# One matmul for each maximum in the third layer, row sums turned by transposes, keys loaded from another queue

## The diff under test

The order of the six products is now (key part, query part) = (0,0), (1,0), (0,1), (2,0), (1,1), (0,2), the first three being the largest. The max jobs use the first 97 rows only: in the third layer the second three products are left out of the maxima (which are only subtracted ahead of the exponential), not out of the scores. "den" turns the whole output of the group by transposes in place of matmuls with a selecting matrix, and the reciprocal picks its columns. The keys of the second and fourth layer are loaded from GpSimd's queue when all eight splits have been stored, where SyncE's queue loaded half of them after four stores and half after eight.

```diff
+PRODUCTS = [(0, 0), (1, 0), (0, 1), (2, 0), (1, 1), (0, 2)]
...
+        def load_keys(eng, L, g):
+            dh, nsub, hpg = ATT[L]["dh"], ATT[L]["nsub"], ATT[L]["hpg"]
+            done = s_kt[g] if L in (1, 3) else s_ks[g]
+            for i, (part, _) in enumerate(PRODUCTS):
+                src = k_parts[part].rearrange("(h d) s -> d h s", d=dh)[:, g * hpg:(g + 1) * hpg, :]
+                r, sub = (i, 0) if nsub == 1 else (i % 3, i // 3)
+                eng.dma_start(KS[r * dh:(r + 1) * dh, 4 * g + sub:4 * g + 4:nsub, :], src).then_inc(done, 16)
...
         def next_keys():        # SyncE
                     for u in range(8):
                         store_key_parts(u)
-                        if L != 1 and u % 4 == 3:
-                            wait_landed(kd)
-                            load_keys(L + 1, u // 2 - 1)
-                            load_keys(L + 1, u // 2)
...
                 if L < 3:       # GpSimd
                     for u in range(8):
                         split_keys(u, staged.take("key")[0])
+                if L in (0, 2):
+                    for c in staged.landed["key"]:
+                        pool.wait_ge(c.sem, c.at())
+                    for g in range(NG):
+                        load_keys(pool, L + 1, g)
...
-                        dve.reciprocal(RD[:, 0:nd], PS[:, bank, 0:nd]).then_inc(s_sf, 1)
+                        sums = PS[:, bank, :].rearrange("p (a w) -> p a w", w=pw)[:, :, dh]
+                        dve.reciprocal(RD[:, 0:nd], sums).then_inc(s_sf, 1)
...
                     if job[0] == "max":
-                        for sub in range(nsub):
-                            rows = 97 if sub == 0 else 96
-                            s = slot_of(j) + sub
-                            ks0 = (g * hpg + j) * nsub + sub
-                            last = mm(PS[:, bank, 0:CK[c]], QS[g][0:rows, s, qt * P:(qt + 1) * P],
-                                      KS[0:rows, ks0, CKO[c]:CKO[c] + CK[c]], start=sub == 0, stop=sub == nsub - 1)
+                        last = mm(PS[:, bank, 0:CK[c]], QS[g][0:97, slot_of(j), qt * P:(qt + 1) * P],
+                                  KS[0:97, (g * hpg + j) * nsub, CKO[c]:CKO[c] + CK[c]], start=True, stop=True)
...
                     elif job[0] == "den":
                         for i in range(TPQ):
-                            last = mm(PS[:, bank, i * hpg:(i + 1) * hpg], OS[job[1] % 2][:, i * P:(i + 1) * P],
-                                      sel[:, 0:hpg], start=True, stop=True)
+                            last = pe.transpose(PS[:, bank, i * P:(i + 1) * P], OS[job[1] % 2][:, i * P:(i + 1) * P], ident[:])
```

More of the change, by code:

```diff
@@ L162, in build @@
         ident = sb("ident", [P, P])
-        sel16 = sb("sel16", [P, 4])
-        sel32 = sb("sel32", [P, 4])
         mask_u8 = sb("mask_u8", [P, NK], u8)
@@ L320, in build @@
         s_ks = [sem(f"s_ks{g}") for g in range(NG)]
+        s_kt = [sem(f"s_kt{g}") for g in range(NG)]
         s_ql = [sem(f"s_ql{i}") for i in range(4)]
@@ L452, in wait_landed @@
                         sp.wait_ge(c.sem, c.at())
[L454 to L462, removed]
             def load_queries(L, t, buf):
@@ L471, in load_queries @@
                 if a["nsub"] == 1:
-                    for row, part in enumerate([0, 0, 0, 1, 1, 2]):
+                    for row, (_, part) in enumerate(PRODUCTS):
                         src = q_parts[part].rearrange("(h d) t -> d h t", d=dh)[:, g * hpg:(g + 1) * hpg, cols]
@@ L519, in _ @@
             wait_landed(kd)
-            load_keys(0, 0)
-            load_keys(0, 1)
+            load_keys(sp, 0, 0)
+            load_keys(sp, 0, 1)
             for L in range(4):
@@ L535, in _ @@
                     wait_landed(kd)
-                    load_keys(0, 2)
-                    load_keys(0, 3)
+                    load_keys(sp, 0, 2)
+                    load_keys(sp, 0, 3)
                 store_max_rows(L, 0)
@@ L664, in _ @@
                     for g in range(NG):
-                        load_keys(2, g)
+                        load_keys(sp, 2, g)
                 else:
@@ L781, in _ @@
                                     base=0, pattern=[[-1, P]], channel_multiplier=1))
[L782 to L785, removed]
             fence(pool, fences)
@@ L1685, in _ @@
             kc, vc, qc = Count(s_kc), Count(s_vc), Count(s_qc)
-            ksc, ks, ql, mr = Count(s_ksc), [Count(s) for s in s_ks], [Count(s) for s in s_ql], Count(s_mr)
+            ksc, ql, mr = Count(s_ksc), [Count(s) for s in s_ql], Count(s_mr)
+            ks_queues = [[Count(s) for s in s_ks], [Count(s) for s in s_kt]]
             pr, use, cs, rx, os_, ot, sf, mx = Count(s_pr), Count(s_pr), Count(s_os), Count(s_rx), Count(s_os), Count(s_ot), Count(s_sf), Count(s_mx)
@@ L1775, in _ @@
                 pe.wait_ge(s_ksc, ksc.at())
+                ks = ks_queues[L % 2]
                 for g in range(NG):
-                    ks[g].step(6 * 16)
+                    ks_queues[L % 2][g].step(6 * 16)
                 for q in range(3):
@@ L1780, in _ @@
                 njob, pair, used, turned = [0], [0], [0], [0]
-                sel = sel16 if dh == 16 else sel32
                 def slot_of(j):
@@ L1793, in side @@
                             pe.wait_ge(s_ql[g], ql[g].at())
-                            pe.wait_ge(s_ks[g], ks[g].at())
+                            pe.wait_ge(ks[g].sem, ks[g].at())
                     elif job[0] == "turn_x" and job[2] == 0:
```

## The program it belongs to

```python
x, ctx_768: (1, 2048, 256), (1, 1601, 192)           # four layers, one after the other
q = (xn @ Wq + bq).reshape(T, H, dh); k, v from ctx  # H, dh: 16, 16; in the third layer 8, 32
att = softmax(q @ k.T * scale); x = x + (att @ v) @ Wo + bo
# then a mixture of experts: 16 (top 4) + shared, 8 (top 2), 8 (top 2), 16 (top 2) + shared
```

## Where the time went without the edit

| | |
|---|---|
| median of the runs | 4466.54 us |
| the profiled execution: time, span | 4481.04 us, 4479.3 us |
| TensorE busy | 4004.6 us, 89% |
| VectorE busy | 2650.2 us, 59% |
| ScalarE busy | 1937.9 us, 43% |
| GpSimd busy | 322.4 us, 7% |
| max matmuls (line 1826) | 4096, mean 347 ns |
| VectorE's reductions of them (line 1257) | 3584, mean 565 ns |
| TensorE's wait in the value projection for ScalarE (line 1736), first and third feed-forward stage | 21.0 us and 14.7 us, once each |

### Its profile

How to read it: one execution, slowest core, us unless ns; L and a number is a source line. 1 busy time by engine, 2 the same in 40 slices (tenths; PEclk the granted TensorE clock), 3 DMA queues, 4 the chain that set the end, 5 groups by cost and what they waited for, 6 DMA issues and landing times. The chain is left out here.

```text
span 4479.3 us, 60914 instructions
## 1 busy us (share of the span) xinstructions
PE 4004.6 (89%) x19174; PEld 1813.1 (40%) x19175; DVE 2650.2 (59%) x5801; ACT 1937.9 (43%) x2306; POOL 322.4 (7%) x588
## 2 busy tenths in 40 slices
PE   5999999799899999948993999998889999996894
PEld 2333333566333333335662343443532333333563
DVE  5888785445788888532224555443258887874122
ACT  1567667222166766712331334333103666763110
POOL 2100000200010000040002100000101000000202
PEclk8999999799699999958996999999697999997997
DMA  6000000400000000052104000000400000001145
GB/s 126 25 16 13 13 9 2 82 19 19 24 26 16 10 13 9 1 198 95 32 29 104 26 15 12 12 8 19 66 20 27 20 11 13 10 4 67 61 143 106
DMA packets 131861, 170.58 MB, mean 38 GB/s; under 512 B 30840, under 2 KB 111936, under 8 KB 129539
## 3 DMA queue, kind: packets, MB, share of 16 engines
q1 hardware_dynamic: 121986, 136.07, 11.7%
q0 software_dynamic: 9600, 31.04, 2.4%
HBM read 114.12 MB, written 54.66 MB: 38 GB/s over the span
## 5 line engine op out<-in xcount | busy, mean ns | idle before, releaser
L1257 DVE TENSOR_REDUCE mx<-ps 128x1 f32<-128x400 f32 (+1 forms) x3584 | 1809.0, 565 | 491.1 <-PE ps L1826 482.5
L986 ACT ACTIVATE probs<-ps,zero_col 128x1024 f32<-128x1024 f32 (+1 forms) x1040 | 1113.3, 1111 | 889.5 <-PE ps L1863 889.4
L1826 PE MATMUL ps<-k_stack,q_stack 97*128 97x400 bf16 (+3 forms) x4096 | 1219.5, 347 | 74.5 <-issue 34.8
L1863 PE MATMUL ps<-q_stack,k_stack 100*128 100x512 bf16 (+2 forms) x3328 | 1081.6, 382 | 4.0 <-ACT probs L986 4.0
L1877 PE MATMUL ps<-probs,v 128*32 128x512 f32 (+2 forms) x5824 | 891.9, 607 | 0.2 <-ACT probs L986 0.2
L1826 PEld LDWEIGHTS ps<-k_stack,q_stack 97*128 97x128 bf16 (+1 forms) x4096 | 343.9, 98 | 1173.7 <-DVE mx L1257 712.3
L986 ACT ACTIVATE probs<-ps,mask_col 128x1024 f32<-128x1024 f32 (+1 forms) x416 | 441.0, 1110 | 259.6 <-PE ps L1863 259.6
L1863 PEld LDWEIGHTS ps<-q_stack,k_stack 100*128 100x128 bf16 (+2 forms) x3328 | 324.7, 100 | 315.7 <-ACT probs L986 55.8
L1532 DVE SCALAR_TENSOR_TENSOR x_res<-ps,comb,x_res 128x256 f32<-128x256 f32 x336 | 148.3, 482 | 175.7 <-PE ps L2027 168.6
L1877 PEld LDWEIGHTS ps<-probs,v 128*32 128x32 f32 (+2 forms) x5824 | 140.0, 111 | 228.4 <-issue 220.2
L2027 PE MATMUL ps<-w_down_s,h_t_s 128*128 128x256 f32 x640 | 149.5, 381 | 4.3 <-ACT h_t_s L1088 4.1
(11 more groups left out here) (250 smaller groups left out, 2823.9 us busy)
## 6 DMA issues: line engine op xcount, KB each, us to landing
q_stack<-q_parts SPq DMA_DIRECT2D x384, 64.0 KB, 2.2
k_stack<-k_parts SPq DMA_DIRECT2D x96, 200.1 KB
q_parts<-qk_part SPq DMA_DIRECT2D x32, 384.0 KB, 2.5
w_up<-in_up SPq DMA_DIRECT2D x17, 704.0 KB, 4.3
x_place<-zeros POOLq DMA_DIRECT2D x2, 5120.0 KB, 28.6
k_parts<-qk_part SPq DMA_DIRECT2D x24, 384.0 KB, 3.2
w_all<-in_up SPq DMA_DIRECT2D x5, 1024.0 KB, 21.4
w_all<-in_down SPq DMA_DIRECT2D x5, 1024.0 KB, 23.6
```

Source lines behind the costliest of these rows:

```text
L986: act.activation(PR[pair[0] % 4][0:r, :, :], PS[0:r, 2 * b:2 * b + 2, :], ACT.Exp, bias=mask_col[0:r, k:k + 1] if L == 3 else zero_col[0:r ...
L1257: ins = dve.reduce_max(MX4[g % 2][:, u, c:c + 1], PS[:, bank, 0:CK[c]], AX.X)
L1826: last = mm(PS[:, bank, 0:CK[c]], QS[g][0:rows, s, qt * P:(qt + 1) * P], KS[0:rows, ks0, CKO[c]:CKO[c] + CK[c]], start=sub == 0, stop=sub ...
L1863: last = mm(PS[0:r, b + i, :], KS[0:rows, (g * hpg + jj) * nsub + sub, k * P:k * P + r], QS[g][0:rows, slot_of(jj) + sub, :], start=sub == ...
```

## Expected

The prediction took TensorE alone to set the pace in the third layer's attention. Its terms, 78 + 23 + 31 - 2 = 130 us, gave 4337 us, between 4305 and 4375 us 8 times in 10.

## On the chip

Faster: a run takes 2.6% less time than it did.

| | median | lowest to highest | ratio to before, 95% interval |
|---|---|---|---|
| before | 4463.3 us (4 runs) | 4457.5 to 4476.6 | |
| with the change | 4350.6 us (4 runs) | 4345.9 to 4355.2 | 0.9743 [0.9717, 0.9770] |

The kernel is 112.7 us faster. The profiled execution after has a span of 4353.4 us. Lines of its page: busy us of the engines, two lines of TensorE and one of VectorE (count, busy us, mean ns, idle time before and who ended it), and the loads of the keys by queue (count, size, median us to landing).

The account below looks back on a forecast made before the run.

Parts of the forecast that it names:

- The third layer's maxima: Third layer's attention: removing one of two max matmuls saves 468 times 0.175 us, 82 us, of which 78 us counted.
- The row sums: "den" jobs: transposes save 0.45 us in each of 64 jobs, 29 us; VectorE may give some back, so 23 us.
- The keys: First and third feed-forward stages: without loads ahead of key stores some 30 us of waits go, TensorE keeps its clock: 31 us.
- 2 us for sharing the DMA engines: Key loads now run beside the first expert weights, but on another queue, keys wanted 100 us or more later: 2 us lost.
- A slower kernel at 4495 us: GpSimd's 24 loads per layer delay expert weights in both stages, third layer stalls on VectorE's banks; slower by over 0.5%: 0.02.

## Review

### Why the prediction was right in direction and 14 us too low

- **The kernel gets faster, 4337 us between 4305 and 4375 us.** It took 4350.6 us. That is inside the range. The forecast gain was 130 us where the medians differ by 113 us. The three parts of the change, each put into the kernel alone, gave 79, 20 and 16 us by their medians, 115 us together, so they add up, and the miss is in the terms: two of the three were too large.
- **The third layer's maxima, 78 us (right).** This is the main cause of the outcome: with one matmul in place of two for each of the third layer's maxima (and the order of the products that this needs), and nothing else changed, the kernel took 4386.0 us beside 4465.2 us, 79 us less. TensorE was busy for all of a 100 us stretch before, and is so after; VectorE, the engine that reduces the maxima and might have become the one waited for, has 58 us of work in it. Each max matmul is worth the 0.175 us between its start and the next, 468 times. Its mean duration in the profile, 347 ns, overlaps its neighbours and would have given twice as much. The 44 jobs ahead of the loop were left out, as VectorE paces them: that lead got only 2 us shorter (44.2 to 42.5 us).
- **The row sums, 23 us (somewhat too large).** With transposes in place of matmuls for the row sums, and nothing else changed, the gain was 16 us (10 to 22). The saving of a job was taken as 0.45 us from how long its instructions are shown to take; from start to next start it is 0.40 us (0.96 us before, 0.56 us after, medians of 64 jobs), 25 us in all. Each group of heads got 0.4 us shorter; what was lost went not to VectorE, as the prediction feared, but at one place in each layer: where the loop over the tokens repeats, TensorE idles 2.4 to 4.0 us in three of the four layers, with the change as before it, and its clock then often falls to half for up to 10 us. In two of these layers it was 0.5 to 1.2 us longer with transposes than with matmuls. The Trainium skill, "TensorE: Matmul & The Clock Gate", section "What's actually happening", says that the throttled state is the default and that activity releases it; these traces agree as far as each fall at that place comes with an idle stretch, the same 2.5 us being followed by a fall in one kernel and by none in another. Whether the transposes themselves make the fall likelier stays open.
- **The keys, 31 us less 2 us for sharing the DMA engines (the step that failed).** The waits fell as forecast, from 21.0 to 4.1 us and from 14.7 to 3.7 us. But with only the keys loaded from GpSimd's queue the kernel gained only 16 us (10 to 21). The term "I count 2 us against it" was mis-sized: 24 loads at once filled all DMA engines for 40 us, the third expert's down weight landed after 22.6 us instead of 2.1 us, TensorE waited 9.6 us and then worked at half clock for 3.8 us. With the same loads issued six at a time, each six just behind a request for weights, the wait was gone: that stage took 11 us less and the kernel 4333.1 us, 13 to 17 us less. So sharing cost 11 us or somewhat more, not 2. The reason given for the 2 us, "on another queue", doesn't keep a small load from waiting: the Trainium skill, "DMA: Bandwidth & Descriptors", section "Issuing engines are not separate DMA queues", says that DMAs of all issuing engines run on the same 16 DMA engines and interleave. The trace agrees: two loads of 128 KB in SyncE's queue took 17.6 and 22.6 us beside GpSimd's. In the third feed-forward stage the next weights were asked for 48 us after the first key load, when all keys had landed, and landed in 3.4 us; there the change gave 16 us.
- **A slower kernel at 4495 us, by expert weights held up and by VectorE's banks short in the third layer.** The first half happened once, for 9.6 us. Of the second the trace shows one wait of 2.6 us for VectorE's reduction, at the repeat of the third layer's loop, and beyond it 0.3 us.

### What to carry to other kernels

Read a matmul's price from start to start in a stretch where TensorE is full, and leave out the stretches that another engine paces; that term held to 1 us. When bulk loads leave the queue of a critical store, ask next which small load is due while they are in flight: another queue removes the waiting in line, not the sharing of the engines, and issuing the bulk in pieces that land between two small loads removed both here. A few us saved many times in a loop can be given back at one place, so compare the loop group by group before calling an engine the limit.

### What the runs showed of the hardware that was not expected

- Where the loop over the tokens repeats, TensorE idled 2.4 to 4.0 us in the first, second and fourth layer of all six kernels, with nothing that the profile names as a releaser; where the loop is entered or left it didn't. In the third layer it idled 0.6 to 1.0 us so and then 0.7 to 1.4 us for VectorE's reduction in the three kernels with two matmuls for a maximum, and 2.4 to 2.6 us at once, put down to VectorE's reduction, in the three with one. The repeat in the first layer with all of the change, a clock at half behind it, and the repeat in the third:

```profile
458.17 1.06 PE L1871 MATMUL ps<-probs,v 128*32 128x512 f32 x8
461.74 0.84 PE L1821 MATMUL ps<-k_stack,q_stack 97*128 97x401 bf16 x2 [2.50 <-issue]
462.38 1.06 PE L1857 MATMUL ps<-q_stack,k_stack 100*128 100x512 bf16 x2
...
2750.75 0.34 PE L1821 MATMUL ps<-k_stack,q_stack 97*128 97x400 bf16 x1 [2.63 <-DVE mx L1255]
```

The first layer's two score matmuls took 1.06 us together; two of the same form took 0.60 us at full clock in the third. In the first layer, with nearly the same idle time (2.50 and 2.44 us), the group of heads took 45.7 us with a fall of 10.2 us behind it and, with the key loads spread, 41.1 us without one: the fall cost 4.6 us.
- What stands in front of a small store in its queue decides when it lands: before the change two stores of split keys, issued right behind twelve loads of 200 KB in SyncE's queue, landed after 16.7 and 17.2 us, and ScalarE waited 22.2 us for a buffer. With no loads in front the same stores landed after 2.5 to 3.0 us, and ScalarE's waits for a buffer in that stage were 2.8 to 4.8 us.
